# Moving two projection units of the next item out of attention, and spreading its score groups, in a transformer layer kernel

### What is the reference?

```python
h = layernorm(x, gamma1, beta1)
Q, K, V = (h @ W + b for W, b in ((Wq, bq), (Wk, bk), (Wv, bv)))     # split into 16 heads
scores = jnp.einsum('bhqd,bhkd->bhqk', Q, K) / np.sqrt(D_HEAD)
scores = jnp.where(causal, scores, -jnp.inf)
ctx = jnp.einsum('bhqk,bhkd->bhqd', jax.nn.softmax(scores, axis=-1), V)
x1 = x + ctx @ Wo + bo
h2 = layernorm(x1, gamma2, beta2)
x2 = x1 + jax.nn.gelu(h2 @ W1 + b1, approximate=False) @ W2 + b2
return x + g * (x2 - x)
```

### Which lines change?

Only the tables of the schedule change. The next item's projections have four units in the attention steps, at three matmuls a step from step 30 to 45, where there were six, from step 22 to 45; units 4 and 5 are done in the projection stage, and the leftover work of the item before that is interleaved with that stage (`TAIL_...`) is renumbered, so that it stands after the same count of units as before. The 14 score groups 30 to 43 stand in steps 8 to 11, 13 to 16, 18 to 20 and 22 to 24 in place of 8 to 21. The guard matmul of the last query tile moves from step 24 to 26, its `split_max` from step 23 to 25; the first transposed scores that need it stay in step 28. In the feed-forward stage the first score group moves from block 0 to block 1, and others follow.

```diff
-FEED_AT = {0: S(0), 1: S(1, 2), 2: S(3, 4), 3: S(5, 6), 4: [("G", 0)] + S(7), 5: S(8, 9), 6: S(10), 7: S(11, 12), 8: S(13, 14),
-           9: S(15), 10: [("G", 1)] + S(16), 11: S(17), 12: S(18, 19), 13: S(20), 14: S(21, 22), 15: S(23, 24)}
+FEED_AT = {1: S(0, 1), 2: S(2, 3), 3: S(4, 5), 4: S(6, 7), 5: [("G", 0)] + S(8), 6: S(9, 10), 7: S(11), 8: S(12, 13),
+           9: S(14, 15), 10: [("G", 1)] + S(16), 11: S(17, 18), 12: S(19), 13: S(20, 21), 14: S(22), 15: S(23, 24)}
 STEP_USES = {s: S(24 + s) for s in range(1, 5)}
-STEP_USES.update({s: S(22 + s) for s in range(8, 22)})
-STEP_USES.update({6: S(29), 7: [("G", 2)], 24: [("G", 3)]})
+STEP_USES.update({s: S(30 + n) for n, s in enumerate((8, 9, 10, 11, 13, 14, 15, 16, 18, 19, 20, 22, 23, 24))})
+STEP_USES.update({6: S(29), 7: [("G", 2)], 26: [("G", 3)]})
-GUARD_SPLIT = {5: 2, 23: 3}
+GUARD_SPLIT = {5: 2, 25: 3}
-TAIL_CTX, TAIL_W, TAIL_ROWS, TAIL_H2 = 6, 7, 8, 10
+TAIL_CTX, TAIL_W, TAIL_ROWS, TAIL_H2 = 4, 5, 6, 8
-EARLY, UNIT_MMS, UNIT_STEP, UNIT_QUOTA = 6, 3 * DK, 22, 3
+EARLY, UNIT_MMS, UNIT_STEP, UNIT_QUOTA = 4, 3 * DK, 30, 3
```

### What did one profiled run look like?

One profiled execution on the slowest core, in us unless ns is written; L12 is line 12 of the kernel. 1 busy time (PEld: TensorE's weight loads), 2 busy tenths in 40 slices (PEclk: granted clock), 3 DMA queues, 4 the chain that ended last, 5 costly groups with the idle time before them and its releaser, 6 DMA issues. The chain is left out here.

```text
span 2636.3 us, 50271 instructions
## 1 busy us (share of the span) xinstructions
PE 2545.4 (97%) x18558; PEld 1362.1 (52%) x18558; DVE 1852.1 (70%) x4871; ACT 1574.9 (60%) x2595; POOL 666.5 (25%) x1308
## 2 busy tenths in 40 slices
PE   8769999999999999999999999999999999999999
PEld 5634554545555454555545455554555545455555
DVE  4777767777685777767677676766767677776862
ACT  5375656647575664756557475665747566475751
POOL 2232221313222131322213122131322213132230
PEclk9579999999999999999999999999999999999999
DMA  5313132131413113131321313122132312314110
GB/s 180 93 45 77 45 77 45 44 79 33 93 33 84 39 46 85 38 88 34 74 52 46 85 37 85 37 62 64 41 81 46 77 45 44 82 31 92 28 39 17
DMA packets 310917, 159.55 MB, mean 61 GB/s; under 512 B 188304, under 2 KB 280464, under 8 KB 310160
## 3 DMA queue, kind: packets, MB, share of 16 engines
q1 hardware_dynamic: 308544, 155.28, 25.0%
q10 hardware_dynamic: 2128, 1.06, 0.2%
HBM read 46.69 MB, written 16.78 MB: 24 GB/s over the span
## 5 line engine op out<-in xcount | busy, mean ns | idle before, releaser
L689 ACT ACTIVATE probs<-trans,small 128x512 f32<-128x512 f32 (+1 forms) x704 | 519.0, 739 | 321.8 <-PE trans L815 305.4
L942 PE MATMUL dense<-w_hi,g_all 128*128 128x512 f16 x2048 | 643.4, 379 | 0.0
L1135 DVE TENSOR_TENSOR pt_lo<-probs,pt_hi 128x512 f16<-128x512 f32 (+1 forms) x704 | 468.4, 666 | 230.3 <-PE value L1015 174.9
L527 POOL TENSOR_SCALAR_AFFINE_SELECT probs<-probs 128x128 f32<-128x128 f32 (+2 forms) x704 | 305.2, 434 | 1040.7 <-ACT probs L689 1038.7
L924 PE MATMUL dense<-h_all,w_hi 128*128 128x512 f16 x1800 | 535.6, 379 | 0.0
L1267 DVE CUSTOM_DVE_ANT_0 score<-score,mask_wide 128x512 f32<-128x512 f32 (+3 forms) x1024 | 483.7, 509 | 67.7 <-PE score L994 67.0
L615 ACT ACTIVATE pt_hi<-probs 128x512 f16<-128x512 f32 (+1 forms) x704 | 410.1, 583 | 43.1 <-POOL probs L527 43.0
L942 PE MATMUL dense<-w_lo,g_all 128*128 128x512 f16 x1024 | 387.9, 379 | 0.0
L924 PE MATMUL dense<-h_all,w_lo 128*128 128x512 f16 x900 | 340.8, 379 | 0.0
L675 ACT ACTIVATE probs<-dense,b,small 128x512 f32<-128x512 f32 x225 | 174.8, 777 | 259.0 <-PE dense L924 258.8
L865 PE MATMUL score<-z_all,w_hi 128*128 128x512 f16 x960 | 288.7, 382 | 11.2 <-DVE rmax L1267 11.2
(11 more groups left out here) (183 smaller groups left out, 3542.0 us busy)
## 6 DMA issues: line engine op xcount, KB each, us to landing
stacks<-g_all SPq DMA_DIRECT2D x360, 128.0 KB, 2.4
xn<-in_x SPq DMA_DIRECT2D x64, 256.0 KB, 2.9
out<-att SPq DMA_DIRECT2D x64, 256.0 KB, 2.2
base<-in_x SPq DMA_DIRECT2D x60, 256.0 KB, 2.9
g_all<-in_L_cond_W SPq DMA_DIRECT2D x4, 2048.0 KB, 10.9
stacks<-w_hi SPq DMA_DIRECT2D x24, 128.0 KB, 2.4
stacks<-max_rows SPq DMA_DIRECT2D x128, 4.0 KB, 1.9
h_all<-row_parts SPq DMA_TRANSPOSE x96, 3.1
```

The lines of the kernel that those rows point to most:

```text
L527: pool.affine_select(out=own, in_=own, compare_op=ALU.is_ge, fill=0.0, base=0, pattern=[[0, heads], [1, P]], channel_multiplier=-1).then_i ...
L689: act.activation(probs[:, g % 3, 0:width], trans_ps[g % 2][:, 0:width], ACT.Exp, bias=log_p, scale=exp_scale).then_inc(exp_done, 1)
L942: mm = pe.matmul(ff_bank(t)[:], gsrc[:, j, t * P:(t + 1) * P], wsrc[:, j], start=(n == 0), stop=(n == F_MMS - 1))
L1135: dve.tensor_tensor(pt_lo[:, g % 2, 0:width], probs[:, g % 3, 0:width], pt_hi[:, g % 3, 0:width], ALU.subtract).then_inc(p_low, 1)
```

### How long did it take before?

| what | value |
|---|---|
| time, median of 3 runs | 2639.24 us (2639.06 to 2640.29) |
| the profiled execution: own time | 2638.0 us |
| the profiled execution: span of the trace | 2636.3 us |
| TensorE (PE) busy | 2545.4 us, 97% of the span |
| VectorE (DVE) busy | 1852.1 us, 70% |
| ScalarE (ACT) busy | 1574.9 us, 60% |
| GpSimd (POOL) busy | 666.5 us, 25% |
| mean granted TensorE clock | 0.98 of full |

### Faster or slower?

Change in run time: +0.4%.

The changed kernel takes 2649.42 us in the median of 7 runs (2647.99 to 2652.08), the kernel before 2639.24 us. The ratio is 1.004, with a 95% interval of 1.0028 to 1.0052: it is slower, by about 10.2 us. The profiled execution of the changed kernel took 2652.08 us, with a span of 2650.4 us; the one before took 2638.0 us. Each is about 1 to 3 us off its kernel's median, so the spans differ by more than the medians do.

What follows compares the result with a forecast made beforehand. TensorE was taken to bound every item after the first, busy 97% of the span. 15 times (1.1 - 0.7) is 6 us, plus 1.1 in the last item, gave about 2645 us, 2629 to 2657 for eight in ten; slower 0.48.

Steps and rivals of the forecast that it cites:

- 6 and 1.1 us: Whole kernel: 15 times (1.1 - 0.7) is 6 us; the last item, without units, pays 1.1 us more.
- Moving units is worth nothing by itself: Items after the first: the moved matmuls cost 0.216 us each wherever they stand, so moving two units gains nothing.
- that wait goes: Step 22: unit 0 no longer waits for VectorE to leave a score bank, 0.7 us an item, 11.2 us in all.
- the guard chain: Last score group to step 28: score matmul, VectorE queue, maximum, split, guard matmul, DMAs; 7.4 us against 6.1 of work.
- The wait is split: Guard matmul in step 26 and scores of step 28: they share a wait of 1.1 us or so an item.
- Item 0: First item, at half clock and on VectorE for a stretch: change put at nothing, give or take 3 us.
- The last item: Last item's attention: no units there, so it pays 1.1 us more.
- K's copies for the score matmuls: Start of the score groups: K's stacks are filled later, but the first score group moves a block later by as much.
- The forecast's 0.4: Each item but the last: guard chain's wait of 1.1 us less unit 0's vanished wait of 0.7 us.
- The strongest other side: Step 24: VectorE arrives without a queue, the chain fits, only the 11 us go: 2628 us; faster 0.21, within 0.2% 0.31.

Runs made afterwards that it cites:

- the three experiments: Changed kernel with score groups, split and guard matmul put back: 2634.38 us; score groups alone put back: 2642.08 us; one VectorE context evacuation moved to step 25: 2641.61 us.

### Why was the prediction right?

The forecast was 2645 us, in a range of 2629 to 2657, with slower as the likeliest; measured were 2649.4 us. (Its own terms, 6 and 1.1 us, add up to 2646.3.) The main cause of the loss is the chain from the last score group to the guard rows of the last query tile: in its new place it holds up TensorE by 0.95 us in each item after the first, while it waits for the guard matmul's input. With the score groups, the split and the guard matmul alone put back, and everything else of the change kept, the kernel took 2634.4 us, 15 us less than with the whole change and 5 us less than the kernel before. The mechanism was forecast; that the size came out so near is in part luck, as the sum behind this list shows.

- *Moving units is worth nothing by itself where TensorE is busy all the time.* Nearly right for items 1 to 14. Two units are 24 matmuls, at 0.216 us each 5.18 us; that much left the attention steps. The stages behind them took 5.45 us more, which is 0.27 over it, and the same with the score groups, the split and the guard matmul put back. Of the 0.27, two waits of 0.08 and 0.09 us are listed, at a score group of the feed-forward stage and at the transposes of the last token tile.
- *Unit 0, the first unit in attention, waits for a score bank; that wait goes, 0.7 us an item.* Right. It was listed with 0.67 us and cost 0.83: a step with a unit took 2.89 us with it (1100.05 to 1102.94 in the trace of before) and 2.06 without (1109.38 to 1111.44).

```profile
1102.94 0.33 PE L815 MATMUL trans<-stacks 98*128 98x128 f16 x3
...
1109.38 0.33 PE L815 MATMUL trans<-stacks 98*128 98x128 f16 x3
...
1111.44 0.33 PE L815 MATMUL trans<-stacks 98*128 98x128 f16 x3
```

- *From the last score group to step 28 the guard chain needs 7.4 us where TensorE has 6.1 us of work, so that it waits 1.1 us or so.* Right in its mechanism, and near in size. From the score matmul's start to step 28 the trace after shows 7.10 us (484.38 to 491.48); 0.95 of it is the wait. VectorE's queue was put at 1.3 us and was 1.35; from the maximum's start to the end of the split it was put at 2.3 and was 2.21. From the guard matmul to the DMA issue it was put at 0.95 and was 0.56 (488.46 to 489.02). With one context evacuation of VectorE moved behind the last score read, the queue fell to 0.64 us, the wait at the guard matmul vanished, and the kernel took 2641.6 us.
- *The wait is split between the guard matmul and the scores of step 28.* In the changed kernel nearly all of it is at the guard matmul. VectorE, idle by then, takes up the copy 0.26 us after the guard matmul's start (488.46 to 488.72), and the second DMA lands at 491.35, just ahead of step 28. Without the wait at the guard matmul, with the score groups alone put back or with the context moved, VectorE takes up the copy 0.65 us after it, since it has the low part of a step's probabilities in hand; 0.25 us is listed in step 28, and 0.40 us lost.
- *Item 0: nothing, give or take 3 us.* This term was mis-sized: it is +3.05 us, at the edge of the stated band. From item 0's first transposed scores to its last values, TensorE took 2.18 us less without the two units, and from there to item 1's first transposed scores 5.23 more. The list of TensorE's waits tells where it went: between 105 and 245 us it adds up to 40.7 us before and 43.9 after, 3.2 us more. In the windows of PE, TensorE was busy for 22.9 of 30 us of attention before, at a mean granted clock of 0.86: the units stood in time that is now waiting. In the trace with the score groups, the split and the guard matmul put back, item 0 is 2.27 us longer than before; the other 0.8 go with their places. The lower clock lies at other places in the two traces, and what that is worth in item 0 was not separated. The windows of the two kernels (us, PE busy, PEld, DVE, ACT, POOL, PE clock, DMA share, GB/s), before and after:

```profile
170.00:200.00 30.00, 22.88 (x227) 12.21 (x227) 22.73 (x44) 21.51 (x40) 11.30 (x23) 0.86 0.10 19
```

```profile
170.00:200.00 30.00, 20.47 (x211) 11.71 (x211) 24.24 (x48) 21.56 (x42) 11.97 (x24) 0.82 0.10 19
```

- *The last item, which has no units, pays 1.1 us.* It paid 0.96.
- *K's copies for the score matmuls come later, but so does the first score group.* Right: no wait for them is listed.

The sum goes the same way as the forecast, with 0.43 us an item in place of 0.4, but it is made of other parts. The forecast's 0.4 is 1.1 less 0.7. Measured up to step 28, the late chain costs 0.99 us and unit 0's wait gives back 0.83, which leaves 0.16; the other 0.27 are in the projection and feed-forward stages, for which the forecast had no term and of which only the two short waits are explained. So of the 10.0 us the forecast's own terms give 3.2 (14 items of 0.16, and 0.96 in the last), the two stages 3.8, and item 0, put at nothing, 3.05.

The strongest other side, that VectorE would reach step 24 without a queue, did not come about. With three score reads fewer before step 22, VectorE did catch up: its output row of step 22 starts 0.18 us after that step's transposed scores on TensorE (481.50 and 481.32), where it was 0.71 before (1100.76 and 1100.05). But that output row is followed by a low part, a score read, the context, another score read and the rows' low part, while TensorE, without unit matmuls, walks through a step in 1.42 to 1.63 us, and the queue is there again.

On the DMAs at the chain's end: the page "DMA: Bandwidth & Descriptors" of the Trainium skill, section "Anatomy of one DMA — SWDGE (gpsimd) path", puts a fixed cost of about 2 us on a DMA, most of it the completion. It says so of DMAs that GpSimd issues, and these are issued by SyncE; the trace after is near it in size, with a median of 1.8 us from issue to landing for 4 KB.

### What carries over to other kernels?

Before moving work off the steps of a pipelined schedule, list what those steps hid: taking filler out makes the steps shorter, and a chain whose ends are a fixed number of steps apart has that much less time. Count such a chain in microseconds, including the queue of the engine in its middle, and put other work of that engine behind the last link rather than ahead of it. And where TensorE idles, as in the first item here, filler costs less than its length: taking two units out saved 2.2 us there, and they cost 5.2 in the full stage behind it.

### What did the runs show of the hardware?

The idle time that the profile lists for TensorE is less than what a wait costs: 0.89 us listed and 0.95 lost, 0.67 and 0.83, 0.25 and 0.40. The ends of matmuls are modelled, and a row of 512 columns lasts 0.38 us where the next can start 0.216 after it. The distance between two marks of the schedule, less that of the same step undisturbed, is the better measure.

After the same wait of 6.5 us near the end, in the last item, the clock came back at different speeds. In the trace before, TensorE resumed between 2544 and 2546 and had its full 2.4 GHz from 2548; in the trace after, it resumed between 2556 and 2558 and ran at 1.2 GHz until past 2562:

```profile
2544.00:2546.00 2.00, 1.33 (x5) 0.69 (x6) 0.00 (x0) 0.00 (x0) 0.00 (x0) 0.50 0.00 0
2546.00:2548.00 2.00, 2.00 (x9) 1.01 (x8) 0.00 (x0) 0.00 (x0) 0.00 (x0) 0.62 0.00 0
2548.00:2550.00 2.00, 2.00 (x16) 1.41 (x14) 0.98 (x3) 1.16 (x2) 0.00 (x0) 1.00 0.00 0
```

```profile
2556.00:2558.00 2.00, 0.75 (x3) 0.43 (x4) 0.00 (x0) 0.00 (x0) 0.00 (x0) 0.50 0.29 63
...
2560.00:2562.00 2.00, 2.00 (x9) 1.41 (x8) 0.00 (x0) 0.67 (x1) 0.00 (x0) 0.50 0.00 0
2562.00:2564.00 2.00, 2.00 (x11) 0.99 (x10) 1.64 (x3) 0.60 (x1) 0.00 (x0) 0.71 0.00 0
```

The matmuls behind it are 1.4 us later in the trace after than the same ones would be by the offset ahead of the wait. It is a part of the 2.7 us by which this one execution lies over its kernel's median. From the first matmul behind the wait to the full clock it took 2.8 us in the trace before and 5.9 in the trace after; in those of the three experiments, which all keep the units' move, it took 4.6, 3.8 and 4.5. So a kernel with the change need not come back as late as this; whether the change has a hand in it was not tried.
